# Spreading a score tile's column bands over the partitions: SBUF-to-SBUF copies in place of a round trip through DRAM

### Which function is being tuned?

```python
def _layer(x, cooccur, wq, bq, wk, bk, wv, bv, scale):
    q = x @ wq.T + bq
    k = x @ wk.T + bk
    v = x @ wv.T + bv
    att = jax.nn.softmax(jnp.einsum('ac,bc->ab', q, k) * scale, axis=-1)
    att = att + cooccur
    return jax.nn.relu(att @ v)
scale = 1.0 / math.sqrt(D_H)
# x1 = layer 0 of x + (x @ wres.T + bres);  x2 = layer 1 of x1 + x1
x1 = _layer(x, adj, wq0, bq0, wk0, bk0, wv0, bv0, scale) + (x @ wres.T + bres)
x2 = _layer(x1, adj, wq1, bq1, wk1, bk1, wv1, bv1, scale) + x1
return _layernorm(x + x2, axis=-1)
```

### What does the change do?

The scratch and its semaphores go. SP issues twelve copies a tile from `mix` to `bands` directly, each of 32 partitions by 2 KB (64 KB); ScalarE's four stay as they are. The load of adjacency n+2 was issued at the end of step n, once the reads of tile n were issued. It is now issued at the start of step n+1, ahead of the copies of tile n+1, once all copies of tile n have landed and not only been issued. Its slot of `mix` is the source of those copies.

```diff
@@ -36,7 +35,7 @@
 SLOTS = 2
 RING = 4
 LAG = GROUP + 1
-BAND_LOADS = 2 * BANDS - 2
+BAND_COPIES = BANDS * (BANDS - 1)
 DMA = 16
 EPS = 1e-5
 Q_SCALE = D ** -0.5
@@ -116,7 +115,6 @@
         bv_raw = y[0:2, 0:LAYERS]
         bv_hi, bv_lo = (q_hl[0:2, 1, 0, c].rearrange("p (l n) -> p l n", l=LAYERS) for c in range(CC))
         last_y = mix[:, 0, 0:GROUP * D].rearrange("p (k c) -> p k c", k=GROUP)
-        scratch = nc.dram_tensor("band_scratch", (SLOTS, CHUNKS, P, BANK), F32).ap()
         probs_by_tile = probs.rearrange("p (i t c) -> p t i c", i=BANDS, c=BAND)
 
         psum = ctx.enter_context(nc.psum_tensor("psum", [P, 8, BANK], F32))
@@ -161,7 +159,6 @@
         x_loaded = [sem(f"x_loaded{i}") for i in range(CHUNKS)]
         adj_ordered = sem("adj_ordered")
         adj_loaded = [sem(f"adj_loaded{i}") for i in range(SLOTS)]
-        bounced = [sem(f"bounced{i}") for i in range(CHUNKS)]
         own_copied = sem("own_copied")
         banded = [sem(f"banded{i}") for i in range(SLOTS)]
         x_came, x_added = sem("x_came"), sem("x_added")
@@ -197,10 +194,6 @@
         def band(of, i):
             return of[i * BAND:(i + 1) * BAND]
 
-        def others(i):
-
-            return [at for at in (slice(0, i), slice(i + 1, BANDS)) if at.start < at.stop]
-
         @block.sync
         def _(sp):
             def load_qk(layer, w):
@@ -220,21 +213,25 @@
                     sp.dma_start(band(mix, i)[:, n % SLOTS], adj_rows[n % TILES, i])\
                         .then_inc(adj_loaded[n % SLOTS], DMA)
 
+            def next_adj(n):
+
+                if 1 <= n < ALL - 1:
+                    if by_copies(n - 1):
+                        sp.wait_ge(own_copied, COPIED[n - 1] * BANDS)
+                        sp.wait_ge(banded[(n - 1) % SLOTS], DMA * BAND_COPIES * COPIED_OF_SLOT[n - 1])
+                    else:
+                        sp.wait_ge(adj_ordered, n // TILES)
+                    load_adj(n + 1)
+
             def spread(n):
                 if n >= SLOTS:
                     sp.wait_ge(tile_turned, (n - SLOTS + 1) * GROUP)
                 for i in range(CHUNKS):
                     sp.wait_ge(combined, n * CHUNKS + i + 1)
-                    for at in others(i):
-                        rows_at = slice(at.start * BAND, at.stop * BAND)
-                        sp.dma_start(scratch[n % SLOTS, i, rows_at], mix[rows_at, n % SLOTS, i * BANK:(i + 1) * BANK])\
-                            .then_inc(bounced[i], DMA)
-                for i in range(CHUNKS):
-                    sp.wait_ge(bounced[i], len(others(i)) * DMA * COPIED[n])
-                    for at in others(i):
-                        sp.dma_start(band(bands, i)[:, n % SLOTS, at],
-                                     scratch[n % SLOTS, i].rearrange("(b c) n -> c b n", b=BANDS)[:, at])\
-                            .then_inc(banded[n % SLOTS], DMA)
+                    for b in range(BANDS):
+                        if b != i:
+                            sp.dma_start(band(bands, i)[:, n % SLOTS, b], band(mix, b)[:, n % SLOTS, i * BANK:(i + 1) * BANK])\
+                                .then_inc(banded[n % SLOTS], DMA)
 
             def load_x_again(g):
                 sp.wait_ge(x_added, CC * g)
@@ -260,13 +257,9 @@
             load_wv(1)
             load_adj(1)
             for n in range(ALL):
+                next_adj(n)
                 if by_copies(n):
                     spread(n)
-                    sp.wait_ge(own_copied, COPIED[n] * BANDS)
-                else:
-                    sp.wait_ge(adj_ordered, n // TILES + 1)
-                if n + SLOTS < ALL:
-                    load_adj(n + SLOTS)
                 if n == TILES - 1:
                     sp.wait_ge(bv_made, 1)
                     for g in range(GROUPS):
@@ -689,7 +682,7 @@
                 gg, k = n // GROUP, n % GROUP
                 if by_copies(n):
                     dve.wait_ge(own_copied, COPIED[n] * BANDS)
-                    dve.wait_ge(banded[n % SLOTS], DMA * BAND_LOADS * COPIED_OF_SLOT[n])
+                    dve.wait_ge(banded[n % SLOTS], DMA * BAND_COPIES * COPIED_OF_SLOT[n])
                 if n == 0:
                     dve.wait_ge(x_lo, 6)
                     dve.wait_ge(x_lo_pool, 2)
```

### Where does the old version spend its time?

One profiled execution on the slowest core, in us unless ns is written; L12 is line 12 of the kernel. 1 busy time (PEld: TensorE's weight loads), 2 busy tenths in 40 slices (PEclk: granted clock), 3 DMA queues, 4 the chain that ended last, 5 costly groups with the idle time before them and its releaser, 6 DMA issues.

```text
span 464.6 us, 6266 instructions
## 1 busy us (share of the span) xinstructions
PE 440.6 (95%) x2084; PEld 366.3 (79%) x2084; DVE 351.0 (76%) x622; ACT 257.7 (55%) x400; POOL 172.7 (37%) x148
## 2 busy tenths in 40 slices
PE   7999979999999999998999998799999999999993
PEld 6888868888888888886789876578888888887782
DVE  3646989766588678899754898787889867997854
ACT  4546646585455665692524654565755475564430
POOL 2200000443444344464982000042556154647561
PEclk9999989999999999999999998999999999999998
DMA  8908898888778878887031777898887898883012
GB/s 274 243 18 225 231 255 253 228 217 209 189 209 226 229 203 219 244 238 155 3 89 45 188 224 231 248 243 259 251 235 227 236 258 242 220 245 91 1 24 67
DMA packets 45375, 89.36 MB, mean 192 GB/s; under 512 B 9116, under 2 KB 17184, under 8 KB 41248
## 3 DMA queue, kind: packets, MB, share of 16 engines
q1 hardware_dynamic: 44128, 88.38, 69.8%
q10 hardware_dynamic: 1152, 0.60, 0.5%
q0 software_dynamic: 64, 0.00, 0.0%
HBM read 63.25 MB, written 25.69 MB: 191 GB/s over the span
## 4 chain that ended last, share of the span: by engine, by line
PE 70%; DVE 14%; ACT 7%; issue 3%; POOL 2%; DMA 2%; SPq 0%; POOLq 0%; DVEq 0%; ACTq 0%
PE psum L985 31%; PE psum L1005 30%; DVE chunk_max L655 5%; ACT probs L444 4%; PE psum L955 4%; PE psum L965 3%; DVE turned L712 2%; POOL ring L301 2%; DMA turned<-x_columns 2%; DVE mix L685 2%; ACT bands L453 1%; PE psum L1024 1%; DVE v_hl L650 1%; DVE probs L679 1%; DVE exp_bias L665 1%
## 5 line engine op out<-in xcount | busy, mean ns | idle before, releaser
L301 POOL TENSOR_TENSOR ring<-turned,ring 128x512 fp32r<-128x512 f32 x112 | 148.3, 1354 | 259.9 <-ACT ring L435 259.9
L985 PE MATMUL psum<-x_hl,q_hl 128*128 128x512 f32 x768 | 184.0, 395 | 7.7 <-ACT probs L444 7.5
L1005 PE MATMUL psum<-ring,v_hl 128*128 128x512 f32 x744 | 175.1, 391 | 3.7 <-ACT ring L435 3.2
L985 PEld LDWEIGHTS psum<-x_hl,q_hl 128*128 128x128 f32 x768 | 145.3, 191 | 39.6 <-issue 9.4
L1005 PEld LDWEIGHTS psum<-ring,v_hl 128*128 128x128 f32 x744 | 138.6, 188 | 35.8 <-issue 4.2
L444 ACT ACTIVATE probs<-psum,exp_bias 128x2048 f32<-128x2048 f32 x32 | 63.1, 1972 | 92.2 <-DVE exp_bias L665 92.1
L655 DVE TENSOR_REDUCE chunk_max<-psum 128x1 f32<-128x512 f32 x128 | 81.7, 679 | 13.8 <-PE psum L985 13.5
L435 ACT ACTIVATE ring<-turned 128x512 fp32r<-128x512 f32 x128 | 72.4, 623 | 28.6 <-PE psum L1005 17.8
L453 ACT ACTIVATE bands<-mix 32x512 f32<-32x512 f32 x120 | 75.4, 629 | 21.2 <-DVE mix L685 19.0
L685 DVE SCALAR_TENSOR_TENSOR mix<-probs,inv_sum,mix 128x512 f32<-128x512 f32 x120 | 82.2, 748 | 1.1
L712 DVE STREAM_TRANSPOSE turned<-bands 128x512 f32<-128x512 f32 x120 | 74.5, 678 | 3.9 <-issue 3.9
(11 more groups left out here) (75 smaller groups left out, 222.4 us busy)
## 6 DMA issues: line engine op xcount, KB each, us to landing
mix<-adj SPq DMA_DIRECT2D x128, 256.0 KB, 5.4
band_scratch<-mix SPq DMA_DIRECT2D x60, 192.0 KB, 4.1
bands<-band_scratch SPq DMA_DIRECT2D x60, 192.0 KB, 2.9
band_scratch<-mix SPq DMA_DIRECT2D x60, 128.0 KB, 3.8
bands<-band_scratch SPq DMA_DIRECT2D x60, 128.0 KB, 2.7
band_scratch<-mix SPq DMA_DIRECT2D x60, 64.0 KB, 3.4
bands<-band_scratch SPq DMA_DIRECT2D x60, 64.0 KB, 2.7
turned<-x_columns SPq DMA_DIRECT2D x4, 512.0 KB, 7.8
```

Of the source, the lines that this page charges most:

```text
L301: pool.tensor_tensor(ring_block(jj, 1), turned_block(jj), ring_block(jj, 0).bitcast(F32), ALU.subtract).then_inc(pool_lo, 1)
L985: ins = nc.tensor.matmul(psum[:, c, :], q_hl[:, gg % 2, a, jc, t * P:(t + 1) * P], x_hl[:, b, jc, c * BANK:(c + 1) * BANK], start=(i == 0 ...
L1005: ins = nc.tensor.matmul(z_ps[:, cc, :], v_hl[:, a, j, cc * P:(cc + 1) * P], ring[:, jj % RING, b], start=(j == 0 and b == 0 and a == 0), ...
```

### What were the times without the change?

| | |
|---|---|
| median time | 464.93 us (464.04 to 465.32, 3 runs) |
| profiled execution: time, and span of its profile | 466.4 us, 464.6 us |
| PE matmul busy | 440.6 us (95%) |
| DVE busy | 351.0 us (76%) |
| ACT busy | 257.7 us (55%) |
| POOL busy | 172.7 us (37%) |
| bytes moved by DMA | 89.36 MB, 192 GB/s on average |
| main DMA queue: packets, share of 16 engines | 44128, 69.8% |
| mean granted TensorE clock | 0.989 |

### What was predicted before the run?

The prediction took TensorE to bound the kernel. A 2.1 us transpose wait goes, plus perhaps 0.5 us from smaller waits, summed as 464.9 - 2.4 = 462.5 us, between 460.0 and 466.0.

### Faster or slower?

Run time went up by 1.2%.

| | before | after |
|---|---|---|
| median time | 465.1 us (464.0 to 465.3) | 471.0 us (467.8 to 471.9) |
| span of the profile | 464.6 us | 469.5 us |
| PE matmul busy | 440.6 us | 442.9 us |
| bytes moved by DMA | 89.36 MB | 65.78 MB |
| share of 16 DMA engines, main queue | 69.8% | 59.8% |

The kernel is slower: ratio 1.0119, 95% interval 1.0069 to 1.0169. A quarter of the DMA traffic is gone, and the kernel is not faster for it.

A forecast was written before the change was run, and what follows sets the result against it.

The forecast's parts named there:

- TensorE bounds the kernel: Where the change acts, TensorE matmuls are busy 440.6 of 464.6 us, so most of what the exchange saves is hidden.
- SP's loop of 11.5 us: SP's writes, reads and adjacency per tile: 11.5 us before, estimated 10 to 11.5 us with direct copies.
- the wait for the landing: On SP, direct copies land in about 2.7 us, the page's figure for a read of the scratch.
- The issue cost of the copies: On SP, twelve copy issues at 0.44 to 0.52 us each take 5.3 to 6.2 us.
- The bands of a tile are whole sooner: Bands whole 8 to 9 us after first issue, not about 11; at layer 1's opening a 2.1 us transpose wait goes.
- Nothing is lost at the layer boundary: At the layer boundary, tile 17's adjacency goes out after the reload of x, still ahead of its use: no loss.
- The rival of the prediction, 470 us: Copies queued behind adjacency take 2 us longer, SP's loop 13 us, some ten tiles lose 0.5 us each; slower: chance 0.16.

### Why was the prediction wrong: SP's longer work per tile made the adjacency late?

The main cause: the engine that issues the adjacency loads and the exchange, SP, had its work per tile (issues, and the wait until the last copy has landed) grow from 8.8 to 10.6 us, against a tile of 10.9 us on TensorE. At that load it hardly works off a delay: in layer 1 the copies of every tile from 18 to 30 began 3.5 to 6.6 us after VectorE had begun the tile's combine (its sum of softmax and adjacency), where the kernel before was back at 0.8 to 1.0 us from tile 23 on. The adjacency of the last tile of a layer, which ScalarE wants early, came late: at tile 31 it was issued at 416.07 us instead of 407.94. With three of the twelve copies of most tiles issued by ScalarE, and the same bytes and waits, the ratio to the kernel before fell from 1.0119 (1.0069 to 1.0169) to 0.9945 (0.9925 to 0.9966); issued by GpSimd, to 1.0012 (0.9989 to 1.0036). In both, ScalarE's wait for an adjacency, 5.2 us in all, was gone.

Where the 4.9 us between the two spans arose, by the starts of the same matmuls in both traces: up to 43 us the slower kernel leads by 0.2 us; the 24 matmuls near 64 us take 8.45 instead of 7.32 us; the late adjacency of tile 15 costs 1.0 us (0.9 us behind at 203, 1.9 at 222); the start of layer 1 gives 0.7 back; the late adjacency of tile 31 costs 3.6 (1.2 behind at 419, 4.8 at 437). The 1.1 us near 64 us is not the change: the version with the last tile's softmax put ahead of ScalarE's reordering runs the same program up to there and took 7.27 us. So about 3.8 us between these two traces are the change's.

Point by point:

- TensorE bounds the kernel, so most of what the exchange saves is hidden: right in the main. TensorE was busy for 94% of the span again, and 23.6 MB less DMA traffic did not make this kernel faster. That it is worth nothing isn't shown: with the same reduced traffic and three copies of a tile issued by ScalarE, the kernel was 0.55% faster than before, and no run here says how much of that is the traffic.
- SP's loop of 11.5 us hardly gets shorter, to an estimated 10 to 11.5 us: this step failed. The loop after, 10.6 us, lay inside the estimate, but by luck: its issues were set too low and the wait for the landing too high (1.45 us from the end of the last issue, for 2.7). The 11.5 us of before did not stand for the kernel. It came from the crowded start of layer 1, where the writes follow an adjacency directly and SP waited 2.9 us for them to land. In an ordinary tile the work took 8.8 us. So the loop got 1.8 us longer, and no term of the sum had this.
- The issue cost of the copies was mis-sized too: 0.44 to 0.52 us each was taken from the DMAs with DRAM on one side, 0.62 us was measured (7.48 us for twelve), 1.3 to 2.2 us more a tile.
- The bands of a tile are whole sooner, so a wait of 2.1 us ahead of a transpose at the start of layer 1 goes: the wait shrank, to 1.0 us, and another took its place. There the combine of tile 20 waited 1.6 us for its adjacency, whose issue stands behind the copies of an earlier tile and their landing. The start of layer 1 gave back 0.7 us in all.
- Nothing is lost at the layer boundary: true of tile 17, which was looked at, and wrong for tiles 15 and 31, which were not. These tiles go to TensorE for their transposes, and ScalarE reorders their adjacency for that before their softmax; at tile 31 it asks 5.6 us after the combine of tile 30 began, where an ordinary adjacency is needed a whole tile after that combine.
- The rival of the prediction, 470 us, named the right engine and, by luck, the right time, since its way was another: copies landing 2 us later, a loop of 13 us and ten tiles losing 0.5 us each. The copies land in 3.0 us (2.7 for a read of the scratch), the loop is 10.6 us, and the loss sits in two places. It deserved a larger chance: an estimate of 10 to 11.5 us of serial work against tiles of 10.9 us leaves no slack.

The wait for landed copies and the copies inside SBUF pull in opposite directions. With the landing wait alone, the scratch kept, the kernel took 507.7 us, a ratio of 1.0874; with both, 1.0119. The wait can't be left out, since the load overwrites what the copies read. And with the scratch kept and only its six reads a tile cut into twelve, it took 514.9 us, a ratio of 1.1021: six issues more are 2.7 us more, and as SP then no longer pauses before the writes, it also waits 2.3 us for them to land. That makes a step of 12.8 us, over TensorE's tile, and TensorE falls behind by 47 us.

What the one wait of 4.1 us at tile 31 costs was read in the trace: ScalarE idle 4.11 us, TensorE idle 2.03 us behind it, then a granted clock of 0.77 and 0.89 in the next two stretches of 5 us, with 24 matmuls at 7.50 us instead of 5.60. With the softmax put ahead of the reordering this fell to 0.9 us of idle and a clock of 1.00, and what TensorE lost at this tile against the kernel before fell from 3.6 to 2.0 us.

The Trainium skill ("DMA: Bandwidth & Descriptors", section "Issuing engines are not separate DMA queues") says that starting DMAs from several engines saves only the sequencer's time, "which is usually small relative to the DMA itself". The runs here agree with the first half: copies issued by ScalarE landed in 2.8 us in the median, those of SP in 3.0. They agree with the second too, taken for one DMA: 0.59 us to issue against 3.0 us to land. But the issues of a tile add up on one queue, 7.5 us for the copies and 1.7 us for the adjacency, and the sum is what stands against the tile of 10.9 us.

Left open: how much of the 1.2% is the issues and how much the landing wait, since the two only matter as a sum against the tile; and why three issues on ScalarE do 0.7% better than three on GpSimd. In the trace GpSimd itself is busier (205.7 us for 172.1), its copies land later (4.2 us in the median), and TensorE waits 2.03 us at the first product blocks of layer 1, where with ScalarE's issues it doesn't. Of the 3.1 us between the two spans, 1.2 us lie behind the last matmul (9.0 us to the end of the span for 7.8). None of that was isolated.

### What carries over to other kernels?

Add up one iteration of the engine that issues DMAs as you would of a compute engine: issues, waits for landing, stores that come every few tiles. Take it from an ordinary iteration and not from a crowded one, and compare it with the iteration of the bounding engine. Close to it, each issue counts, and here a quarter of the traffic saved did not make up for it; ask then which consumer wants its data earliest, and move a few issues to a queue that idles.

### What did the runs show of the hardware that was not expected?

- A DMA of 64 KB took SP 0.59 us to issue with both ends in SBUF (median of 360), and 0.42 us from DRAM to the same place (median of 360 in the version that kept the scratch and read it in twelve pieces a tile).
- The same 64 KB copy issued by ScalarE landed in 2.8 us in the median, issued by GpSimd in 4.2, issued by SP in 3.0 (3.2 in the version with GpSimd). GpSimd spent 0.5 us of its own time on each.
- A load of 1 MB whose source has a leading dimension of 4 took 19 us as one issue; as four issues of 256 KB each landed in 4.6 us.
- Copies inside SBUF landed later than reads of the scratch: 3.0 us in the median for 64 KB, against 2.7 us for 64 KB from the scratch in the kernel before and 1.9 us in the version with twelve pieces.
